# Edge counts on TensorE, a self product inside the spread, and sums by source fused with their linear layer and norm

### Which function is being tuned?

```python
n = layernorm(x)                                   # 3125 x 256
gathered = edge_weight[:, None] * n[dst]           # 50000 x 256
neigh = segment_sum(gathered, src, 3125)
x = x + n @ w[:256] + neigh @ w[256:] + bias
# the mixture of experts that follows starts from layernorm(x) and its mean over all nodes
```

### What does the change do?

In edges, the marks become bf16 and 400 edges lie on each of 125 partitions. Matmuls with a one-column selector count the marks of all partitions into PSUM. The place of an edge comes from a matmul that ranks it (edges of other blocks get a far value), plus an offset, and VectorE keeps the minimum over the blocks. ScalarE counts the dst marks. The tables of both orders are computed side by side. Windows by source now hold 256 edges (225 of them), two on each partition.

In spread_rows, each turn of 16 windows also takes one block of nodes through a transpose and the product with the self half of the weights and the bias, added to x.

reduce_net replaces three phases. A turn is 9 windows of two matmuls each into one of five sum banks; additions alternate between two halves of agg. Marks are made for three windows at a time. Once a turn, one finished block passes through transpose, the product with the neighbour half, the addition to x, the statistics, the norm and the sum over nodes.

```diff
-        s.EP = -(-edges // P)
-        s.ELAST = edges - (P - 1) * s.EP
+        s.PP = max(p for p in range(1, P + 1) if edges % p == 0)
+        s.EP = edges // s.PP
         bound = (edges + s.NB * (P - 1)) // P
         s.NT = -(-bound // U) * U
+        s.R = 9
+        s.NW = -(-((edges + s.NB * (2 * P - 1)) // (2 * P)) // s.R) * s.R
...
+        hot1 = sb("hot", [P, NB, EP], BF16)
+        early = c.xs[:, :, :, :].rearrange("p b q d -> p (b q d)")
+        hot = lambda k, b: hot1[0:PP, b, :] if k else early[0:PP, b * EP:(b + 1) * EP]
...
-            s.wait_ge(filled, 8)
-            for k, a in enumerate((dst, src)):
-                s.dma_start(key[0:P - 1, k, :], a[0:(P - 1) * EP].rearrange("(p t) -> p t", t=EP)).then_inc(loaded, 16)
-                s.dma_start(key[P - 1:P, k, 0:sh.ELAST],
-                            a[(P - 1) * EP:sh.E].rearrange("(p t) -> p t", p=1)).then_inc(loaded, 16)
...
+            s.dma_start(dk[0:PP, 0:EP], dst.rearrange("(p t) -> p t", t=EP)).then_inc(d_in, 16)
+            s.dma_start(c.x[:, 0:NB - 1, :], x[0:(NB - 1) * P, :].rearrange("(b p) d -> p b d", p=P)).then_inc(x_in, 16)
+            s.wait_ge(capped, 1)
+            with nc.allow_non_contiguous_dma(reason="one key of each partition"):
+                s.dma_start(dk[0:PP - 1, EP:EP + 1],
+                            dst[EP:PP * EP].rearrange("(p t) -> p t", t=EP)[:, 0:1]).then_inc(d_in, 16)
...
+                if k == 0:
+                    v.wait_ge(d_in, 32)
+                    after(v.tensor_scalar(blk[0:PP, 0, :], dk[0:PP, 0:EP], 7, None, ALU.logical_shift_right))
+                else:
+                    v.wait_ge(s_in, 16)
+                    after(v.tensor_scalar(blk[0:PP, 1, :], sk[0:PP, :], 7, None, ALU.logical_shift_right))
                 for b in range(NB):
-                    ins = v.tensor_scalar(hot[:, b, :], blk[:, k, :], float(b), None, ALU.is_equal)
-                after(ins)
-                v.tensor_reduce(cnt[:, k, :], hot[:, :, :], AX.X, ALU.add).then_inc(counted, 1)
-                v.wait_ge(counted, k + 1)
-            v.wait_ge(xloaded, 32)
+                    v.tensor_scalar(hot(k, b), blk[0:PP, k, :], float(b), None, ALU.is_equal).then_inc(marked, 1)
...
+            v.tensor_tensor_scan(seen[:, :], one[0:NB, :], psR[0:NB, 1, 0:EP], 0.0, ALU.mult, ALU.add).then_inc(scanned, 1)
...
+            def nearest(b):
+                v.wait_ge(ranked, b + 1)
+                a, w = near[0:PP, b % 2, :], psR[0:PP, b % 2, 0:EP]
+                if b < 2:
+                    v.tensor_scalar(a, w, first[0:PP, b:b + 1], None, ALU.add).then_inc(nearer, 1)
+                else:
+                    v.wait_ge(nearer, b - 1)
+                    v.scalar_tensor_tensor(a, w, first[0:PP, b:b + 1], a, ALU.add, ALU.min).then_inc(nearer, 1)
+            v.wait_ge(x_in, 32)
             for b in range(NB):
                 ins = v.bn_stats(stats[:, b, :], c.x[:, b, :])
-            after(ins)
+                if b % 3 == 2:
+                    nearest(b // 3)
...
-            for b in range(NB + 1):
-                if b >= 2:
-                    v.wait_ge(placed, b - 1)
-                if b < NB:
-                    v.tensor_tensor_scan(scan[:, b % 2, :], one[:, :], hot[:, b, :], base0[:, b:b + 1], ALU.mult,
-                                         ALU.add).then_inc(scanned, 1)
-                if b >= 1:
-                    v.wait_ge(scanned, b)
-                    v.copy_predicated(place[:, :], hot[:, b - 1, :], scan[:, (b - 1) % 2, :]).then_inc(placed, 1)
...
+                for b in range(NB):
+                    t.wait_ge(marked, k * NB + b + 1)
+                    ins = t.matmul(psR[0:NB, k, 0:EP], pick[0:PP, NB - 1 - b:2 * NB - 1 - b], hot(k, b),
+                                   start=(b == 0), stop=(b == NB - 1))
+                ins.then_inc(counted, 1)
...
+            def place(b):
+                if b >= 2:
+                    t.wait_ge(nearer, b - 1)
+                w = psR[:, b % 2, 0:EP]
+                t.matmul(w, rank[0:PP, :], hot(1, b), start=True, stop=False)
+                for q in range(2):
+                    ins = t.matmul(w, sel[:, q, b, :], split[:, q, :], start=False, stop=(q == 1))
+                ins.then_inc(ranked, 1)
...
+            def count(b):
+                a.wait_ge(marked, b + 1)
+                if b >= 2:
+                    a.wait_ge(tallied, b - 1)
+                a.activation(junk[0:PP, b % 2, :], hot(0, b), ACT.Copy, accum_out=cnt[0:PP, b:b + 1]).then_inc(tallied, 1)
+            for b in range(NB):
+                count(b)
+            a.wait_ge(counted, 1)
+            a.wait_ge(tallied, NB)
...
+                    if j == U // 2 and not first:
+                        take(i - 1)
+            def take(i):
+                if isinstance(i, int) and i < 1:
+                    return
+                x = flat(c.x[:, bass.ds(i - 1, 1), :])
+                v.wait_ge(down, i)
+                v.tensor_tensor(x, psO[:, 0:D], x, ALU.add).then_inc(taken, 1)
...
+                    if h == 4 and not first:
+                        t.wait_ge(picked, i)
+                        t.wait_ge(xT_done, i)
+                        for k in range(KC):
+                            ins = t.transpose(psX[:, k * P:(k + 1) * P], xin[:, k * P:(k + 1) * P], c.ident[:, :])
+                        ins.then_inc(xturned, 1)
+                    if h == 10 and not first:
+                        t.wait_ge(xT_done, i + 1)
+                        t.wait_ge(taken, i)
+                        for k in range(KC):
+                            t.matmul(psO[:, 0:D], xT[:, k * P:(k + 1) * P], ws[:, k, :], start=(k == 0), stop=False)
+                        t.matmul(psO[:, 0:D], c.ones[0:1, :], bias[:, :], start=False, stop=True).then_inc(down, 1)
...
+                    if h == 0 and not first:
+                        a.copy(xin[:, :], flat(c.xn[:, bass.ds(i - 1, 1), :])).then_inc(picked, 1)
+                    if h == 6 and not first:
+                        a.wait_ge(xturned, i)
+                        a.copy(xT[:, :], psX[:, 0:D]).then_inc(xT_done, 1)
...
+    KC, B, T = D // P, 5, 3
+    turns = sh.NW // R
...
+                for j in range(R):
+                    if not (isinstance(i, int) and i == 0):
+                        s.wait_ge(summed, R * i + j - R + 1)
+                    s.dma_start(rows[:, j, :, :].rearrange("p o f -> p (o f)"),
+                                dram.spread[bass.ds(at[j], 2 * P), :].rearrange("(p o) f -> p (o f)", o=2)).then_inc(row_in[j], 16)
...
+            g.memset(c.agg[:, 10:20, 0:2 * D], 0.0).then_inc(cleared, 1)
...
+            def keys(i, z):
+                for j in range(z, z + T):
+                    g.wait_ge(row_in[j], 16 * i + 16)
+                if not (isinstance(i, int) and i == 0):
+                    g.wait_ge(ready, (i - 1) * (R // T) + z // T + 1)
+                tick(g, ticks)
+                base = c.base[1][:, bass.ds(R * i + z, T)].rearrange("p (t o) -> p t o", o=1).to_broadcast([P, T, 2])
+                g.tensor_tensor(krel[:, z:z + T, :], rows[:, z:z + T, :, D], base, ALU.subtract).then_inc(keyed, 1)
+            def pick(i):
+                b = block_of(g, ahead, i)
+                g.wait_ge(added, R * i)
+                g.wait_ge(turned, i)
+                tick(g, ticks)
+                g.tensor_tensor(nin[:, :], flat(c.agg[:, b, 0:D]), flat(c.agg[:, b, D:2 * D]), ALU.add).then_inc(picked, 1)
+            def turn(i):
+                keys(i, 0)
+                keys(i, T)
+                if not (isinstance(i, int) and i == 0):
+                    pick(i)
+                keys(i, 2 * T)
...
+            def collect(i):
+                b = block_of(g, reg, i)
+                g.wait_ge(normed, i)
+                g.wait_ge(total, i)
+                g.tensor_tensor(c.colsum[:, :], c.colsum[:, :], flat(c.xn[:, b, :]), ALU.add).then_inc(total, 1)
...
+            def window(i, j):
+                if j % T == 0:
+                    t.wait_ge(ready, i * (R // T) + j // T + 1)
+                if j >= B:
+                    t.wait_ge(added, R * i + j - B + 1)
+                elif not (isinstance(i, int) and i == 0):
+                    last = j + B if j + B < R else j
+                    t.wait_ge(added, R * (i - 1) + last + 1)
+                for o in range(2):
+                    ins = t.matmul(psA[:, j % B, 0:D], hot[:, j, o, :], rows[:, j, o, 0:D], start=(o == 0), stop=(o == 1))
+                ins.then_inc(summed, 1)
+            def network(i, j):
+                if j == 3:
+                    if isinstance(i, int) and i == 1:
+                        t.wait_ge(w_in, 16)
+                    t.wait_ge(picked, i)
+                    t.wait_ge(nT_done, i)
+                    for k in range(KC):
+                        ins = t.transpose(psT[:, k * P:(k + 1) * P], nin[:, k * P:(k + 1) * P], c.ident[:, :])
+                    ins.then_inc(turned, 1)
```

(191 more changed lines are left out.)

534 lines of the change are left out of this document (215 added, 319 removed).

### What does the profiler show before the change?

One profiled execution on the slowest core, in us unless ns is written; L12 is line 12 of the kernel. 1 busy time (PEld: TensorE's weight loads), 2 busy tenths in 40 slices (PEclk: granted clock), 3 DMA queues, 4 the chain that ended last, 5 costly groups with the idle time before them and its releaser, 6 DMA issues. The chain is left out here.

```text
span 2967.0 us, 53091 instructions
## 1 busy us (share of the span) xinstructions
PE 2340.6 (79%) x10224; PEld 1490.6 (50%) x10225; DVE 1476.5 (50%) x4161; ACT 743.1 (25%) x2117; POOL 1476.5 (50%) x1520
## 2 busy tenths in 40 slices
PE   0157777774999749969888987899999964999997
PEld 0023333332444538846666665233333344888886
DVE  5843333334999652344444442677777735222221
ACT  0445555551000114531222121000000011233332
POOL 0457777774000202137777774777777720344443
PEclk9985555555999869978999999999999966999999
DMA  1023333333777110034444344777777774222123
GB/s 56 0 78 99 101 100 101 103 104 101 216 215 211 37 36 8 18 102 115 116 118 119 116 119 74 208 207 209 207 208 209 204 233 113 38 35 34 33 35 68
DMA packets 249129, 334.10 MB, mean 113 GB/s; under 512 B 102653, under 2 KB 187609, under 8 KB 249012
## 3 DMA queue, kind: packets, MB, share of 16 engines
q0 software_dynamic: 83968, 229.76, 28.0%
q1 hardware_dynamic: 135156, 76.35, 9.2%
q10 hardware_dynamic: 29952, 27.38, 3.4%
HBM read 257.13 MB, written 82.74 MB: 115 GB/s over the span
## 5 line engine op out<-in xcount | busy, mean ns | idle before, releaser
L1238 POOL DMA_INDIRECT g_grows<-table,g_idx x832 | 790.9, 951 | 322.9 <-issue 188.0
L1250 PE MATMUL g_psA<-g_grows,g_hot 128*128 128x256 f32 (+1 forms) x1664 | 708.1, 528 | 129.2 <-DMA g_grows<-table,g_idx 101.8
L1250 PEld LDWEIGHTS g_psA<-g_grows,g_hot 128*128 128x128 f32 x1664 | 279.7, 197 | 475.2 <-DVE agg L1270 195.4
L582 POOL DMA_INDIRECT spread_rows<-pay,placei x416 | 407.1, 979 | 177.5 <-ACT pay L562 93.1
L1270 DVE TENSOR_TENSOR agg<-g_psA,agg 128x512 f32 x416 | 287.2, 690 | 125.4 <-PE g_psA L1250 79.5
L506 DVE TENSOR_SCALAR hot<-row,base,rec_w 128x128 bf16<-128x128 f32 x416 | 164.9, 397 | 326.2 <-DMA spread_rows<-pay,placei 309.2
L1270 DVE TENSOR_TENSOR xn<-g_psA,xn 128x256 f32 x416 | 176.2, 423 | 264.8 <-PE g_psA L1250 239.4
L532 PE MATMUL psG<-xs,hotT 128*128 x1248 | 294.3, 401 | 7.3 <-ACT pay L562 0.2
L683 PE MATMUL psA<-rows,hot 128*128 128x256 f32 x832 | 248.8, 432 | 40.3 <-DVE hot L671 40.3
L523 PE MATMUL psH<-identb,hot 128*128 128x128 bf16 x416 | 114.5, 285 | 190.3 <-DVE hot L506 178.3
L1996 POOL DMA_INDIRECT sums<-e_y,token_to x56 | 123.3, 2201 | 258.1 <-DVE e_y L1969 246.0
(11 more groups left out here) (300 smaller groups left out, 2723.9 us busy)
## 6 DMA issues: line engine op xcount, KB each, us to landing
rows<-spread_rows SPq DMA_DIRECT2D x208, 128.5 KB
rows<-spread_rows ACTq DMA_DIRECT2D x208, 128.5 KB
e<-in_L_ffn_W_dram SPq DMA_DIRECT2D x16, 1024.0 KB
g_grows<-table,g_idx POOLq DMA_INDIRECT x832
rec_w<-records SPq DMA_DIRECT2D x416, 2.0 KB
spread_rows<-pay,placei POOLq DMA_INDIRECT x416
table<-g_out SPq DMA_DIRECT2D x25, 256.0 KB, 2.5
sums<-x SPq DMA_DIRECT2D x1, 3200.0 KB
```

The costliest lines, as they stand in the source:

```text
L582: g.indirect_dma_start(dram.spread, bass.IndirectOffsetOnAxis(ap=place[:, j:j + 1], axis=0), pay[:, j, :], None, bounds_check=sh.E - 1, oo ...
L1238: g.indirect_dma_start(m.rows[:, j, :], None, m.table, bass.IndirectOffsetOnAxis(ap=m.idx[:, j:j + 1], axis=0)).then_inc(m.row_in[j], 16)
L1250: t.matmul(m.psA[:, j % m.B, 0:m.F], m.hot[:, j, :], m.rows[:, j, :], start=True, stop=True).then_inc(m.summed, 1)
```

### How long did it take before?

| what | us |
|---|---|
| median of three runs | 2969.45 |
| the profiled execution | 2968.82 |
| its span in the profile | 2967.0 |
| DVE first works on the keys, at | 34.11 |
| spread: first and last windows lie within | 165 to 712 |
| clearing of agg (L665), one instruction | 10.7 |
| GpSimd's indirect DMA in the spread (L582), 416 issues | 407.1 busy, 177.5 idle before them |
| DVE's additions of the sums (L602), 416 | 172.7 busy |
| joining of the two halves of agg (L619) | 6.8 |
| linear layer, TensorE (L769) | 48.1 busy |

### What happened to the run time?

The edit saved 4.7% of the run time.

The changed kernel takes 2829.44 us (median of four runs, 2828.63 to 2830.43), and the kernel before 2969.84 us in the same comparison. The ratio is 0.9527, with a 95% interval of 0.9513 to 0.9541. The profiled execution took 2829.7 us and has a span of 2827.9 us.

The account below looks back on a forecast made before the run. VectorE was taken to bound the edge ordering, and VectorE and TensorE were nearly full in the reduction. 2969 - 55 (edges) + 5 (spread) - 90 (reduction, linear layer, norm) gave about 2830 us, between 2785 and 2872.

Parts of the forecast that it names:

- -55 us in the ordering of the edges: Ordering of the edges, bounded by VectorE: four gains sum to 72 us, of which 55 us were counted.
- +5 in the spread: Spread of rows: the self product adds about 4 us of TensorE work to a 16-window turn; 5 us lost overall.
- -90 in the sums with linear layer and norm: Reduction, linear layer and norm: 370 us become 280, with 25 turns at 263 us plus start and tail.
- the discount: Ordering of the edges: 55 us counted instead of the 72 of the sum, because ScalarE's norm chain becomes the next limit.
- the two reductions of marks: Ordering of the edges: both VectorE reductions, 10.34 us each, go, for 20.7 us less.
- additions from PSUM in place of scans and copies: Ordering of the edges: 25 additions of about 0.6 us each replace 26.8 + 15.1 us, 27 us less.
- an earlier start: Ordering of the edges: fewer loads bring VectorE's start forward by about 10 us.
- building both tables together: Ordering of the edges: building the two tables together brings about 14 us.
- ScalarE's chain of norms: Ordering of the edges: the norm chain starts later relative to the gains and becomes the next limit; 55 us, not 72.
- TensorE in the ring that paces the scatters: Spread: part of the self product falls in the ring pacing the scatters, unless denser work lifts the clock; 5 us lost.
- the slower case that I named, half clock in both stages: Spread and reduction: TensorE stays at half clock; spread loses 60 us, reduction turns take 20 us; about 3,110 us; slower 0.025.
- a turn of 9 paired windows at 10.5 us: Reduction: 8.3 us of sums and 1.5 us of network on TensorE, about 10.5 us with waits; 25 turns are 263 us.

### Why was the prediction right, and where its terms were off?

The forecast was 2830 us, and 2829.44 us was measured. Its sum was -55 us in the ordering of the edges, +5 in the spread and -90 in the sums with linear layer and norm; the traces show -61.2, +0.5 and -79.6 us, and +1.2 us behind them. The first two came out 6 and 4.5 us better than forecast and the other two 10 and 1 us worse, so the closeness to 0.6 us is luck; the size and the place of the gain are not.

**The main cause.** 139 us of span went, all before the routing. 61 us went before the spread, where VectorE's serial program that orders the edges took 50.8 us less and began 12.7 us earlier, and 80 us because reduction, linear layer and norm became one phase: from the last scatter to the routing it took 377.0 us before and 297.4 us after. Of the 80 us about 28 come from hiding the network in the sums, 29 from a shorter network, 16 from faster sums and 6 from a quicker start.

**The edges were bounded by VectorE, as forecast; the discount was laid to the wrong cause.** The forecast added four gains, 20.7 us for the two reductions of marks, 27 for additions from PSUM in place of scans and copies, 10 for an earlier start and 14 for building both tables together, 72 us in all, and counted 55, because ScalarE's chain of norms would become the next limit. With the two reductions put back on VectorE alone, at 21.1 us together, the spread began 21.4 us later, at 128.1 instead of 106.7 us, and the kernel took 20 us more: they counted whole. The 25 additions were forecast at 0.6 us each; they take 15.3 us instead of 41.9, 26.6 less, but they also wait 8.8 us for TensorE's ranking matmuls, which the sum left out, so that term is worth about 18 us. The start came 12.7 us earlier. Of the 50.8 us by which VectorE's program shrank some 12 are left for the tables and all the rest of it, near the 14 forecast; no run tries them alone. The chain of norms is indeed the next limit: it now ends at 98.55 us, 4 us after VectorE's last instruction, where before it ended 36 us ahead of it. But this took only 2.4 us of the gain. So the discount of 17 us was too large by 6, and most of what should have been in it was TensorE's ranking and not the norms.

**The step that failed in mechanism: TensorE in the ring that paces the scatters.** I added 5 us because part of the self product would fall in the ring that paces the scatters, that is the round from the landing of one scatter through mark, row product and scaling to a later scatter from the same buffer. It did not. With the third and lowest bf16 part of the row products left out of the spread, the kernel took 2828.87 us, the same as the changed kernel, and the scatters kept their pace at half clock, although the row products of a window took 0.53 us instead of 0.63, which in the ring would have given back some 42 us. Scatters start every 1.28 us in the kernel before, after the change and in that run: GpSimd is busy 0.98 us with each, and about 0.3 us lie between them. TensorE's work there is off the path, so a product of 25 blocks fitted in at 0.5 us. What fills the 0.3 us, and whether GpSimd or the queue behind it holds the pace, was not tried. This also bears on the slower case that I named, half clock in both stages: in the spread half clock cost nothing with the lighter product (with the full one it was not tried), and in the sums the clock stayed at 0.99 (2.4 GHz), so it did not arise.

**The step that was mis-sized: a turn of 9 paired windows at 10.5 us.** It takes 11.0 us (276.3 over 25). The sum had 9.8 us of TensorE's work and 0.7 us of waits; from 700 to 900 us TensorE was busy 85% of the time, 9.4 us a turn, and idle for 1.7 us. So the work was right and the waits were too small. What they left out is a load into VectorE's registers: nine block numbers, loaded just before the marks for which TensorE waits next, take 2.07 us at the median. With the load moved behind those marks, one line, the kernel took 2807.02 us, 22 us less than the changed kernel, and a turn 10.1 us, of which TensorE is idle 9%, 0.9 us. The term as a whole fell short by 10 us: the turns took 13 us more than the 263 forecast and start and tail 4 us more (21.1 against 17), while the stage before the change had taken 377.0 us and not the 370 from which the forecast started.

**The reasons for the 80 us were right, and their shares are now known.** I had named the marks saved by paired windows and the hiding of linear layer and norm under the sums. With the network (product, addition to x, statistics, norm and sum over nodes) run after the last window, and GpSimd starting a block before it collects the one two before, the kernel took 2854.58 us: hiding is worth 26 us net by the ratios (28 us in the traces). The sums alone take 240 us and the network behind them 73, the fused turns 276 and their tail 9. The new form of the sums, paired windows with marks for three at once, is worth 16 us (256.6 to 240.3); pairs by themselves were not tried. All this holds with the register load in its old place; what hiding is worth once it is moved was not measured. A shorter network accounts for 29 us (102.2 to 72.8 us after the sums) and the start of the phase for 6 us. A first form of the same run, in which GpSimd collected each block before it started the next, took 2909.38 us, at 4.7 instead of 2.7 us a block. That one reordering of waits was worth 55 us, twice what the fusion brings; how much of it came by way of the granted clock, 0.50 there and 0.80 with the better order, is open. How the 29 us divide between the half product moved into the spread, the joining of the halves and the single pass over x was not tried.

### What carries over to other kernels?

Cost a stage by the engine that its pace follows, and test that with less work on the others: TensorE, busy 77% of the spread, had nothing to do with its time, which made that the place to put a product. When such a test lowers the granted clock, count what the engine's work became and not the instructions taken out. Count register loads as instructions of the engine that waits for them; nine values for 2.07 us, once a turn, in front of the marks, cost 22 us in all, and moving one line wins them back. Price a short network fused into a loop against its own best separate form: that took 73 us behind the sums, the fused one lengthened the turns by 36, and the fusion brought 26 us; against a separate form with a poor order of waits it would have seemed to bring 78.

### What did the hardware show that I had not expected?

The load of nine consecutive int32 values from SBUF into VectorE's registers takes 0.85 us at best and 2.07 us at the median, though it waits for nothing that the profile shows; single values take 0.31 us on VectorE, 0.29 us on GpSimd and 0.28 us on ScalarE in the same phase. The kernel before loads sixteen values in its sums in 1.10 us at the median, so the number of values does not explain it, and no run here does:

```profile
L612 DVEq TENSOR_LOAD <-blkno x26: 1097/1102/1126, 724.4 to 974.3; - x26
```

The Trainium skill, page "DMA: Bandwidth & Descriptors", section "Latency and other measured facts", gives about 600 ns as the floor of a `tensor_load`, without the number of values or the memory. The rows here show less for one value from SBUF, 0.28 to 0.31 us, and the measurement decides.

In the spread the granted clock was 0.54 before, 0.71 after the change and 0.50 with a third of the row products left out, and the stage took 538.7, 539.2 and the same 539 us, with the first mark at 107.4 and the last scatter at 645.6 us plus 0.98 in the last. A low clock in the profile was no loss here.
